# Windowed attention with two convolutions, four images: image boundary rearranged on one core

**Trace summary.** One profiled execution on the slowest core, in us unless ns is written; L12 is line 12 of the kernel. 1 busy time (PEld: TensorE's weight loads), 2 busy tenths in 40 slices (PEclk: granted clock), 3 DMA queues, 4 the chain that ended last, 5 costly groups with the idle time before them and its releaser, 6 DMA issues.

```text
span 851.1 us, 19126 instructions
## 1 busy us (share of the span) xinstructions
PE 761.1 (89%) x5704; PEld 537.6 (63%) x5704; DVE 660.4 (78%) x2142; ACT 605.7 (71%) x1287; POOL 483.2 (57%) x1041
## 2 busy tenths in 40 slices
PE   0479999999788999999888999999989899999988
PEld 0347777766356777767445777776735677777753
DVE  6558888878657888878675888887866788888575
ACT  1498888765478888876457888877556888886651
POOL 5468677752237777764144776776233677776410
PEclk9999999999999999999999999999999999999999
DMA  7110123000231030300052013110014212000004
GB/s 250 56 29 30 48 108 106 1 1 1 87 125 55 28 128 0 106 1 2 1 166 70 29 30 126 52 55 1 1 56 137 64 34 78 0 1 2 1 1 148
DMA packets 17655, 47.14 MB, mean 55 GB/s; under 512 B 2080, under 2 KB 2720, under 8 KB 17568
## 3 DMA queue, kind: packets, MB, share of 16 engines
q1 hardware_dynamic: 17568, 46.09, 16.6%
HBM read 37.69 MB, written 8.39 MB: 54 GB/s over the span
## 4 chain that ended last, share of the span: by engine, by line
PE 44%; issue 19%; DVE 16%; POOL 11%; ACT 8%; DVEq 1%; DMA 0%; SPq 0%; ACTq 0%; POOLq 0%
PE y_ps L998 12%; PE o_ps L1065 7%; PE pt_ps L1055 5%; PE s_ps L1044 5%; POOL ln_rs L715 4%; PE s_ps L1087 4%; DVE ln_st L540 3%; ACT qk_n L840 3%; PE ox_ps L1014 3%; PE y_ps L969 2%; ACT sc L855 2%; PE t_ps L1023 2%; ACT v_bd L848 2%; DVE h_hi L509 2%; PE y_ps L993 1%
## 5 line engine op out<-in xcount | busy, mean ns | idle before, releaser
L840 ACT ACTIVATE qk_n<-y_ps,ln_nr,ln_rs 128x128 f32<-128x128 f32 x256 | 103.5, 456 | 81.8 <-POOL ln_nr L718 81.1
L998 PE MATMUL y_ps<-w_hi,x_hi 128*128 128x192 f16 (+1 forms) x512 | 149.9, 293 | 0.0
L998 PE MATMUL y_ps<-w_hi,x_lo 128*128 128x192 f16 (+1 forms) x512 | 149.5, 292 | 0.0
L998 PE MATMUL y_ps<-w_lo,x_hi 128*128 128x192 f16 (+1 forms) x512 | 149.5, 292 | 0.0
L728 POOL TENSOR_TENSOR sc<-sc,mx 128x512 f32<-128x512 f32 x128 | 133.7, 1045 | 22.0 <-DVE mx L566 21.5
L1065 PE MATMUL o_ps<-v_bd,pt 128*128 128x66 f32 x1024 | 128.6, 268 | 0.0
L1065 PEld LDWEIGHTS o_ps<-v_bd,pt 128*128 128x128 f32 x1024 | 124.5, 192 | 0.2
L551 DVE TENSOR_TENSOR sc<-s_ps,biasS 128x512 f32<-128x512 f32 x128 | 86.5, 676 | 47.4 <-PE s_ps L1044 45.4
L540 DVE BATCH_NORM_STATS2 ln_st<-y_ps 128x6 f32<-128x128 f32 x384 | 88.7, 286 | 42.6 <-PE y_ps L998 35.5
L715 POOL TENSOR_TENSOR ln_rs<-ln_ve,neg_half 128x3 f32<-128x3 f32 x128 | 113.0, 883 | 10.7
L711 POOL TENSOR_TENSOR ln_ve<-ln_mv,eps_y 128x3 f32<-128x3 f32 x128 | 24.8, 194 | 154.1 <-DVE ln_mv L545 153.8
(11 more groups left out here) (161 smaller groups left out, 1636.5 us busy)
## 6 DMA issues: line engine op xcount, KB each, us to landing
xs<-in_x_sh_dram SPq DMA_DIRECT2D x32, 576.0 KB, 3.9
xst<-in_x_al_dram SPq DMA_DIRECT2D x16, 512.0 KB, 6.8
xf<-in_x_al_dram SPq DMA_DIRECT2D x32, 256.0 KB, 4.2
out_dram<-xf SPq DMA_DIRECT2D x32, 256.0 KB, 2.4
wst<-in_wqkv_dram SPq DMA_DIRECT2D x1, 768.0 KB, 3.8
w1s<-in_w_dram SPq DMA_DIRECT2D x1, 256.0 KB, 8.7
w2s<-in_w_dram SPq DMA_DIRECT2D x1, 256.0 KB, 8.7
biasS<-in_bias_t_dram SPq DMA_DIRECT2D x1, 256.0 KB, 9.4
```

The lines of the kernel that those rows point to most:

```text
L840: ins = act.activation(qk_n[j][:, t, :].rearrange("p (h y x) -> p h y x", h=HEADS, y=2), by_head(y_ps[j][:, E * t:E * (t + 1)]), ACT.Identity,
L998: ins = pe.matmul(y.rearrange("p (t e) -> p t e", t=3)[:, :, cols], xx[r % 2][:, s, a % 2, 2 * TS * (a // 2):2 * TS * (a // 2 + TS)], ww[: ...
```

**Timings so far.**

| quantity | value |
|---|---|
| time, median of 3 runs | 852.89 us (851.65 to 853.03) |
| profiled execution: its time, its span | 853.24 us, 851.1 us |
| TensorE busy | 761.1 us (89%) |
| VectorE (DVE) busy | 660.4 us (78%) |
| ScalarE (ACT) busy | 605.7 us (71%) |
| GpSimd (POOL) busy | 483.2 us (57%) |
| mean granted TensorE clock, over the span | 0.984 of full speed |
| chain that ended last | PE 44%, issue 19%, DVE 16%, POOL 11%, ACT 8% |

**Computes.**

```
xn  = (x - mean_c) / sqrt(var_c + 1e-5)            # per channel over the image
q,k,v = 3x3 conv of every 16x16 window of xn, pixels of 2x2 phases moved to channels
q,k,v = layernorm over the 128 features of a token, with gains and biases
o   = softmax(q k^T * scale + bias_table) v         # 8 heads, 64 tokens per window
xr  = xn + pixel_shuffle(o @ proj_w^T + proj_b)
out = x + xr + conv3x3(gelu(conv3x3(xr, c1w) + c1b), c2w) + c2b
```

**Patch.**

- Steps 0 to 3 join the head, and the loop over images is written out in the program (the loop over the middle steps stays).
- The next image's mean and variance are made in steps 31 to 33, in the bank of `t_ps`; its first row (and the ScalarE and VectorE part of its second) in steps 34 and 35.
- The last two `c1` tiles stand behind the first convolution of the next image, in step -4. The eight `c2` tiles follow in steps -4 to 2, in five banks instead of four; three of them are the banks of `pt_ps`, `o_ps` and `ox_ps`.
- The final sum is split: `sum_input` adds xr to the reloaded input (all eight tiles of it loaded and given their bias during steps 21 to 34), and `result` adds the `c2` tile in one operation from PSUM.

The middle of the diff, cut:

```diff
-        o_ps = psum("o_ps", [P, HP, 2, VW])
+        o_bank = psum("o_bank", [P, 512])
+        o_ps = o_bank[:, 0:HP * 2 * VW].rearrange("p (h w d) -> p h w d", h=HP, w=2)
...
-        xf = [sb(f"xf{i}", [P, 512]) for i in range(NXF)]
-        yt = [sb(f"yt{i}", [P, 512]) for i in range(2)]
+        xf = [sb(f"xf{i}", [P, 512]) for i in range(T2N)]
...
-        FIRST, BODY, BODIES = 4, 8, 2
-        HEAD = range(-4, 0)
-        EPILOGUE = range(FIRST + BODY * BODIES, PAIRS + 4)
+        BODY, BODIES = 8, 2
+        HEAD = range(-4, 4)
+        EPILOGUE = range(HEAD.stop + BODY * BODIES, PAIRS + 4)
 
         c_ps = [y_ps[0][:, :], y_ps[1][:, :], s_ps[:, 0, :], s_ps[:, 1, :]]
 
-        def head(b, step, tile=None, tile_first=False):
+        def head(b, step, last=None):
 
             for i in HEAD:
-                if tile is not None and tile_first:
-                    tile(b - 1, T2N - len(HEAD) + HEAD.index(i))
-                step(i, b * PAIRS, b * (PAIRS // 2), b * NROW, b * (NROW // 2), 0)
-                if tile is not None and not tile_first:
-                    tile(b - 1, T2N - len(HEAD) + HEAD.index(i))
+                step(i, b * PAIRS, b * (PAIRS // 2), b * NROW, b * (NROW // 2), 0, b, last=last)
...
-        c1_bank = [c_ps[t % 2 if t < 4 else (t + 2) % 4] for t in range(T1N)]
-        c2_bank = [c_ps[k] for k in (3, 0, 1, 2, 3, 2, 3, 2)]
+        t_bank = t_ps[:, :, :, :].rearrange("p t m n -> p (t m n)")
+        c1_bank = [t_bank if t == 10 else c_ps[t % 2 if t < 4 else (t + 2) % 4] for t in range(T1N)]
+        pt_bank = pt_ps[:, :, :].rearrange("p h n -> p (h n)")
+        c2_bank = [c_ps[3], c_ps[2], pt_bank, o_bank[:, :], ox_ps[:, :], pt_bank, o_bank[:, :], ox_ps[:, :]]
+
+        c2_in = {-4: (0, 1), -3: (2,), -2: (3,), -1: (4,), 0: (5,), 1: (6,), 2: (7,)}
+        result_in = {-3: (0, 1), -2: (2,), -1: (3,), 0: (4,), 1: (5,), 2: (6,), 3: (7,)}
+        start_in = {-2: 0, -1: 1, 2: 2, 3: 3}
+        bias_in = {21: 0, 23: 1, 25: 2, 27: 3, 29: 4, 31: 5, 33: 6, 34: 7}
+        stats_in = {27: (0,), 28: (1, 2), 29: (3, 4), 30: (5, 6, 7)}
...
-            with e.Fori(0, B - 1) as b:
-                image(b, True)
-            image(B - 1, False)
+        def images(image):
+
+            for b in range(B):
+                image(b, b < B - 1)
...
+                sp.wait_ge(stored, b * (T2N * 16) + 16)
+                for t in range(T2N):
+                    sp.dma_start(xf[t][:, :], x_al[b, :, 512 * t:512 * (t + 1)]).then_inc(xf_loaded, 16)
                 if followed:
 
                     sp.wait_ge(xr_begun, b * 4 + 5)
                     load_image(b + 1)
-                    row(b + 1, 0)
-                    row(b + 1, 1)
-                for t in range(NXF):
-                    reload(b, t)
-                if followed:
-                    row(b + 1, 2)
-                    row(b + 1, 3)
+                    for r in range(4):
+                        row(b + 1, r)
...
-            def scales(b):
+            def mean_scale(b):
 
                 v.wait_ge(gn_pe, b * 2 + 1)
-                v.tensor_copy(gm[:, 0:1], ox_ps[:, 0:1]).then_inc(gn_chain, 1)
+                v.tensor_copy(gm[:, 0:1], t_ps[:, 0, 0, 0:1]).then_inc(gn_chain, 1)
                 v.wait_ge(gn_chain, b * 7 + 2)
                 v.tensor_tensor(gm[:, 1:2], gmv[:, 0:1], gm[:, 0:1], ALU.subtract).then_inc(gn_chain, 1)
                 v.wait_ge(gn_chain, b * 7 + 3)
                 v.scalar_tensor_tensor(gm[:, 2:3], gm[:, 1:2], gm[:, 1:2], gmv[:, 1:2], ALU.mult, ALU.add).then_inc(
                     gn_dve, 1)
+
+            def variance(b):
+
                 v.wait_ge(gn_pe, b * 2 + 2)
-                v.tensor_scalar(gm[:, 3:4], ox_ps[:, 0:1], GN_EPS, None, ALU.add).then_inc(gn_dve, 1)
+                v.tensor_scalar(gm[:, 3:4], t_ps[:, 0, 0, 0:1], GN_EPS, None, ALU.add).then_inc(gn_dve, 1)
+
+            def row_scales(b):
...
+                if followed and i == PAIRS:
+                    mean_scale(b + 1)
+                if followed and i == PAIRS + 1:
+                    variance(b + 1)
+                if followed and i == PAIRS + 3:
+                    for r in range(2):
+                        row(r, (b + 1) * NROW)
...
+                if last is not None and i == -4:
+                    for t in range(BORDER1, T1N):
+                        low(last, t)
+                    border(last, T1N, 2)
+                if last is not None:
+                    for t in result_in.get(i, ()):
+                        sum_input(last, t)
+                        result(last, t)
...
-                if PAIRS - 4 <= i < PAIRS and followed:
-                    for j in range(2):
-                        stats(b + 1, 2 * (i - (PAIRS - 4)) + j)
+                if followed:
+                    for j in stats_in.get(i, ()):
+                        stats(b + 1, j)
+                    if i == PAIRS - 2:
+                        moments(b + 1)
                 for t in low_in.get(i, ()):
                     low(b, t)
+                if followed and i == PAIRS + 1:
+                    row_scales(b + 1)
+                    start_scales(b + 1)
+
+            def sum_input(b, t):
+
+                v.wait_ge(xf_biased, b * T2N + (t + 1))
+                v.scalar_tensor_tensor(xf[t][:, :], xr[:, T2R * t:T2R * (t + 1), :].rearrange("p i j -> p (i j)"),
+                                       x_down[:, 0:1], xf[t][:, :], ALU.mult, ALU.add).then_inc(xr_summed, 1)
 
             def result(b, t):
                 v.wait_ge(c2_done, b * T2N + (t + 1))
-                v.scalar_tensor_tensor(yt[t % 2][:, :], c2_bank[t], c2_scale[:, 0:1],
-                                       xr[:, T2R * t:T2R * (t + 1), :].rearrange("p i j -> p (i j)"),
-                                       ALU.mult, ALU.add).then_inc(res_added, 1)
-                v.wait_ge(res_added, b * T2N + (t + 1) + RES0)
-                v.wait_ge(xf_biased, b * T2N + (t + 1))
-                v.scalar_tensor_tensor(xf[t % NXF][:, :], yt[t % 2][:, :], x_down[:, 0:1], xf[t % NXF][:, :],
-                                       ALU.mult, ALU.add).then_inc(y_ready, 1)
+                v.wait_ge(xr_summed, b * T2N + (t + 1))
+                v.scalar_tensor_tensor(xf[t][:, :], c2_bank[t], y_down[:, 1:2], xf[t][:, :], ALU.mult,
+                                       ALU.add).then_inc(y_ready, 1)
...
+                if followed and i == PAIRS + 1:
+                    inverse(b + 1)
+                if followed and i == PAIRS + 3:
+                    for z in range(2):
+                        low(0, z, (b + 1) * PAIRS, (b + 1) * NROW)
...
+                if i in bias_in:
+                    biased_input(b, bias_in[i])
+                if i == PAIRS + 2 and followed:
+                    act.wait_ge(xn_scales, b + 2)
+                    for r in range(2):
+                        row(r, (b + 1) * NROW, (b + 1) * (NROW // 2))
+                    for z in range(2):
+                        high(0, z, (b + 1) * PAIRS, (b + 1) * NROW)
+                if i in start_in:
+                    if last is not None:
+                        act.wait_ge(xr_split, last * NROW + NROW)
+                        act.wait_ge(xr_summed, last * T2N + 2 * (start_in[i] + 1))
+                    act.wait_ge(gn_chain, b * 7 + 7)
+                    start_xr(start_in[i])
+
+            def biased_input(b, t):
+
+                if t == 0:
+                    act.wait_ge(xf_loaded, b * (T2N * 16) + T2N * 16)
+                act.activation(xf[t][:, :], xf[t][:, :], ACT.Identity, bias=vec[:, C2B:C2B + 1]).then_inc(xf_biased, 1)
...
             def image(b, followed):
                 steps(act, b, step, followed)
                 for t in range(11, T1N):
                     c1_out(b, t)
-                if followed:
-                    act.wait_ge(xn_scales, b + 2)
-                    for r in range(2):
-                        row(r, (b + 1) * NROW, (b + 1) * (NROW // 2))
-                for r in range(2):
-                    if followed:
-                        for z in range(2):
-                            high(r, z, (b + 1) * PAIRS, (b + 1) * NROW)
-                    for t in (2 * r, 2 * r + 1):
-                        bias(b, t)
-
                 act.activation(wait_exp[:, :], vec[:, 0:1], ACT.Exp)
                 if followed:
-                    head(b + 1, step, bias_and_start, tile_first=True)
-                else:
-                    for t in range(T2N - len(HEAD), T2N):
-                        bias(b, t)
+                    for z in range(2):
+                        high(1, z, (b + 1) * PAIRS, (b + 1) * NROW)
+                if followed:
+                    head(b + 1, step, b)
...
+                elif t == 10:
+                    if b < B - 1:
+                        pe.wait_ge(gn_dve, (b + 1) * 3 + 3)
+                    else:
+                        pe.wait_ge(qkt_done, (b + 1) * (PAIRS // 2))
...
+                    elif last is not None:
```

(134 more changed lines are left out.)

22 lines of the change are left out of this document (5 added, 17 removed).

**Effect.** Change in run time: -2.2%.

The changed kernel took 833.0 us (median of 4 runs, 832.15 to 835.37) against 852.7 us before (median of 4 runs, 851.65 to 853.03): 19.7 us less, a ratio of 0.9775 (95% interval 0.9754 to 0.9797).

A forecast was written before the change was run, and what follows sets the result against it. The prediction took TensorE to bound the kernel. From 852.9 us it subtracted 13 us of idle time at the image boundaries and 0.7 us at the very end, giving 839 us, with a range of 831 to 848 us.

The forecast's parts named there:

- boundary term: At the three image boundaries, TensorE's idle time could give back 15.8 us; 13 us of it was taken.
- The clock: At the boundaries, the clock may stay up when TensorE no longer idles: at most 3 us each, low end 831 us.
- Time given back: Late steps may stretch by one or two microseconds each, from ScalarE's early rows, bias operations and VectorE's waits in steps 32, 33.
- The strongest way to the other side: A late first row holds up c1, GELU, border and c2, and steps wait for banks: 3 to 4 us per boundary, 863 us.
- The very end: Behind the last c2 tile of the kernel, one VectorE operation of 0.75 us falls away.

**Why the prediction was right, and where its steps missed.**

The prediction was 839 us in a range of 831 to 848 us, faster with a chance of 0.88; measured were 833.0 us after 852.7 us. Direction and range held, and the mechanism that was named was right: no matmul goes, TensorE's idle time at the image boundaries does. That the sum came within 6 us is partly luck: it took the boundaries at 13 us where they gave 26.9 us, set nothing against it where the rest of the images took back 8.8 us, and left out the loop over images.

- **The main cause.** Two things made the kernel faster, and each is worth more with the other. One is the new order, and in it the c2 tiles (those of the second convolution) laid into steps 0 to 2, in which the next image's attention pipeline is not yet full. The other is that the loop over images is written out. The new order alone, with the loop kept, took 846.6 us; the written-out loop alone, in the old order, 846.0 us; both together 833.0 us, after 852.7 us. With the c2 tiles taken out of steps 0 to 2 and all else left as changed, the kernel took 845.8 us, 12.8 us more, the time of the old order with its loop written out: without this filling the rest of the new order gives nothing. With the filling TensorE waited for long only once in a boundary of 59 to 61 us, 3.9 us for the first row; before, it waited in the first boundary for the mean (2.2 us), for a c2 bank (2.5 us) and for the normalised q and k (4.3 us, of which 2.7 us are left when only the loop is written out). The three boundaries held 30.7 us of its idle time before and 14.2 us after.
- **The size of the boundary term (said: 13 of 15.8 us of idle time).** It was mis-sized: the three boundaries shrank by 26.9 us. The stretches that the prediction counted ended too early and compared with TensorE's busy share between them, so part of the boundary's idle time was taken as normal, and busy time was taken as fixed. It wasn't: 10.4 us of the 26.9 us are less busy time, for the same matmuls but for four one-column ones a boundary.
- **The clock (said: at most 3 us a boundary, and only as the low end).** It belonged in the sum. (1 - granted clock) times length, over the three boundaries, is 12.3 us before and 7.2 us after: about 5 us of TensorE's time, lost at the lower of its two levels (half speed, 1.2 of 2.4 GHz). The busy time of the changed kernel by stretch shows a fall (PE busy is the first number behind the length, the granted clock the first behind the five engines):

```profile
211.00:216.80 5.80, 1.96 (x13) 1.07 (x11) 3.11 (x7) 5.53 (x8) 2.38 (x3) 1.00 0.46 135
216.80:217.70 0.90, 0.86 (x7) 0.66 (x8) 0.90 (x2) 0.00 (x0) 0.90 (x1) 0.99 0.79 302
217.70:221.10 3.40, 3.40 (x15) 1.93 (x13) 3.06 (x8) 0.00 (x0) 0.42 (x1) 0.50 0.12 44
```

  TensorE was busy 1.96 of 5.80 us while it waited for the first row; then the work came, and 0.9 us into it the clock fell to 0.50. The Trainium skill says in "TensorE: Matmul & The Clock Gate", section "Part 1: The HAM clock gate", that the clock is gated by how busy the array has been recently. By that rule the trace agrees: the fall follows the thin stretch. But the clock doesn't follow the sum of the idle time. With the scales and rows made behind step 35 again, and conv of pair 0 behind the last c1 tiles, TensorE was idle for 4.5 us more in the three boundaries, in waits of at most 2.3 us, and the product was 1.8 us, not 7.2 us. Over the whole span it was 3.3 to 7.5 us in that kernel's four executions, 6.6 to 10.0 us in those of the changed kernel. So making the scales early took idle time out and gave some clock away. That the one wait of 3.9 us is what lowers the clock is read from the trace and was not run by itself.
- **The loop over images (not in the sum).** This step was missing. With nothing but the loop written out, the kernel before took 846.0 us, 6.8 us less: around the first jump back TensorE's weight loads had stood idle for 3.0 us and VectorE for 2.6 us with no engine to wait for. With that loop written out on both sides the new order is worth 13.0 us (846.0 to 833.0 us), close to the 13.7 us of the prediction's sum; with the loop kept on both sides it is worth about 6.8 us (846.6 us after 853.4 us). In the new order the jump costs more: with the loop put back the kernel took 846.6 us, 13.6 us more, and TensorE stood still for 5.1 us at a jump, for no other engine. That this is the fetching of code was not shown.
- **Time given back (said: the late steps may stretch by one or two microseconds each).** Right in kind, but taken at nothing in the sum. From conv of pair 8 to the last product with v the images took 2.8, 2.1, 1.9 and 2.0 us more. About 1 us of it falls into the late steps of every image, the last too, which makes no next scales; with the scales moved back behind step 35 it stayed. TensorE's waits for the output copy, over the whole span, rose as ScalarE took over the bias operations:

```profile
PE ox_ps L1014 <- ACT ot L827: 2.0, 4, 0.5
```

```profile
PE ox_ps L1036 <- ACT ot L845: 5.8, 8, 1.1
```

  The first line is of the kernel before, the second of the one after: 3.8 us more in four images, about the 1 us of each. In the trace a bias operation of 0.73 us stands on ScalarE in step 25 ahead of the copies of step 26, with no gap. That this is the cause is read from the trace and not shown by a run; a kernel with most of the bias operations moved earlier, but one each still in steps 21 and 25, waited the same 5.8 us. In the first image the rest is settled in part: with the making of the weights' low parts and the four ScalarE operations that start xr at their old places it got 1.8 us back. The other 1 us of images 1 to 3 was not tested. It lies between conv of pair 8 and of pair 16; in the second image TensorE waits there for 0.9 us for the normalised q and k, after two operations of 1.2 us that start xr on ScalarE.
- **The strongest way to the other side (said: a late first row holds up c1, GELU, border and c2, 863 us).** The wait came as described, 3.9 us at each boundary. The wait for a bank came too, 0.7 us each time, at conv of pair 8. They did not turn the result, since the boundary had lost more idle time than that; and TensorE had conv of pair 0 to run while the last row of xr was split. Where the two last c1 tiles and four c2 tiles stood ahead of conv of pair 0, with the early rows, c1 tile 11 waited 5.2 us for that row, and the kernel took 849.2 us.
- **The very end (said: 0.75 us less).** The end behind the last product with v became 0.8 us shorter: one VectorE operation of 0.75 us follows the last c2 tile, not two. What the split sum does at the boundaries was not run by itself.
- **The parts don't add.** Undone alone, the filling costs 12.8 us, the loop 13.6 us and the early scales and rows 4.6 us (837.6 us), 31.0 us for a gain of 19.7 us. The loop alone was measured in both orders, 6.8 us in the old and 13.6 us in the new; in the profiled executions it was 5.7 and 8.0 us of span, so how much more it costs in the new order is unsure. That a stall is partly hidden behind the others while these remain would explain it, and wasn't shown.

**What to carry to other kernels.**

When a software pipeline restarts, count its first steps up to the first one of normal length, and look for independent work of the bounding engine to put into each of them, one tile a step; here the same tiles bunched ahead of them left the new order with no gain. Read a jump back as a cost of its own: look for an "issue" wait near the loop's end, and measure it again when the code around it changes. And when idle time of TensorE goes, take the clock into the sum from the rows of the stretch, and look at how the idle time that is left lies: here the kernel with one wait of 3.9 us a boundary lost more to the clock (7.2 us) than the one with 4.5 us more idle time in waits of at most 2.3 us (1.8 us).

**What the runs showed of the hardware.**

A jump back of the loop over images cost 2.0 to 3.5 us at a boundary of the kernel before (boundaries of 69.8 and 69.1 us, 66.3 and 67.1 us written out), and in the new order TensorE stood still for 5.1 us with no other engine as releaser. With steps 0 to 2 bare, 5.5 us more of idle time over three boundaries came with 6.3 us more of time lost to the clock (13.5 after 7.2 us). With the scales made late, 4.5 us more of idle time, in waits of at most 2.3 us, came with 5.4 us less of it (1.8 after 7.2 us).
